# Rounding in two pieces, an earlier layout of unit 1, and feed-forward mixes over the raw weights, in an attention and feed-forward block on eight cores

## The edit

- `lo` is now two subtractions (`c` 0 and 1), each of one of the two planes of `parts`, about a step apart; only the second one signals.
- Unit 1 is split partly ahead of the first slot, and its layout is issued at the end of step 2 instead of step 3 of unit 0: first all rounded parts, then the rests. The near layout of unit 0 starts after the first of two pieces of `hi`. The weights of unit 2 are split ahead of the first slot.
- Value products of later units (`v_first`) stand behind step 1 instead of step 0, and weight loads and splits stand at steps 4, 8 and 9 instead of 9, 10 and 11. `out_project(0, prev)` stands behind the first score tile of step 1 instead of behind the second one of step 0.
- The maxima are spread otherwise over the steps, those of unit 1 from step 4 instead of step 6.
- The feed-forward's mixes lie in the raw weights' buffers instead of the first value buffer, and start a step earlier.
- In the last unit the second output projection stands in the ending, ahead of the last scaling. The row of maxima of the last unit is placed by SP and not by ACT; `xb` is in four pieces.

```diff
@@ -150,7 +150,7 @@
         at[2, "a"] += far_row(u)
         if nxt < NP:
             at[2, "a"] += [("operands", dict(u=nxt, part=1)), ("operands_rest", dict(u=nxt))]
-        at[0, "b"] += out_project(0, prev)
+        at[1, "a"] += out_project(0, prev)
         at[1, "b"] += visit(prev, 9, 10, 11) + visit(u, 0) + acc(prev, 9, 10, 11) + acc(u, 1)
         at[3, "b"] += row_sums(1, prev)
         at[2, "b"] += out_project(1, prev)
@@ -158,7 +158,7 @@
         at[7, "a"] += out_project(3, prev)
     else:
         at[1, "b"] += visit(u, 0) + acc(u, 1)
-    at[0, "b"] += v_first
+    at[1, "c"] += v_first
     at[8, "b"] += v_second
     at[3, "b"] += visit(u, 1, 2) + acc(u, 2, 3)
     at[6, "b"] += visit(u, 3, 4, 5) + acc(u, 5, 6)
@@ -166,29 +166,32 @@
     if after < NP:
         at[2, "a" if u else "c"] += project(0, 0, after)
         at[3, "a"] += project(0, 1, after) + turn(0, after)
-        at[6, "c"] += split(0, after)
+        at[(6, "c") if u else (7, "a")] += split(0, after)[:2]
         at[7, "b"] += project(1, 0, after)
         at[8, "a"] += project(1, 1, after) + turn(1, after)
-        at[10, "c"] += split(1, after)
+        at[7, "b"] += split(0, after)[2:]
+        at[9, "c"] += split(1, after)[:2]
+        at[10, "c"] += split(1, after)[2:]
     if third < NP:
-        at[9, "a"] += [("wload", dict(u=third))]
-        at[11, "c"] += [("whi", dict(u=third)), ("wlo", dict(u=third))]
+        at[4, "c"] += [("wload", dict(u=third))]
+        at[8, "c"] += [("whi", dict(u=third))]
+        at[9, "a"] += [("wlo", dict(u=third))]
     if u % 2 and third < NP:
         at[3, "c"] += [("wvload", dict(u=third))]
-        at[10, "c"] += [("wvhi", dict(u=third)), ("wvlo", dict(u=third))]
+        at[8, "c"] += [("wvhi", dict(u=third))]
+        at[9, "a"] += [("wvlo", dict(u=third))]
     if u == 0:
-        at[0, "c"] += [("wvhi", dict(u=2)), ("wvlo", dict(u=2)), ("whi", dict(u=2)), ("wlo", dict(u=2))]
-        at[1, "c"] += split(0, 1)
-        at[2, "c"] += split(1, 1)
+        at[1, "c"] += split(1, 1)[:1]
+        at[2, "c"] += split(1, 1)[1:]
         for s, first, count in ((0, 8, 5), (1, 13, 5), (2, 18, 6)):
             at[s, "a"] += maxima(0, first, count // 2)
             at[s, "b"] += maxima(0, first + count // 2, count - count // 2)
         for s in range(4):
             at[s + 2, "c"] += values(s, 2)
         at[3, "a"] = far_row(0) + at[3, "a"]
-        at[3, "c"] += [("operands", dict(u=1, part=h)) for h in range(2)] + [("operands_rest", dict(u=1))]
+        at[2, "c"] += [("operands", dict(u=1, part=h)) for h in range(2)] + [("operands_rest", dict(u=1))]
     if nxt < NP:
-        counts = (0, 0, 0, 0, 3, 3, 2, 2, 1, 3, 3, 3) if u else (0, 0, 0, 0, 0, 0, 3, 4, 1, 4, 4, 4)
+        counts = (0, 0, 0, 0, 4, 3, 2, 2, 2, 3, 2, 2)
         done = 0
         for s, count in enumerate(counts):
             mine = maxima(nxt, done, count)
...
         at[3, "c"] += [("bo", {})]
-        at[4, "c"] += [("xb", {})]
+        for q, (s, place) in enumerate(((4, "c"), (5, "a"), (5, "b"), (5, "c"))):
+            at[s, place] += [("xb", dict(q=q))]
     if u == NP - 3:
+        at[11, "a"] += ffn(0, "xsum")
         at[11, "c"] += [("ffw", {})]
     if u == NP - 2:
-        for f, s in enumerate((0, 4, 8, 11)):
+        for f, s in ((1, 4), (2, 8), (3, 11)):
             at[s, "a"] += ffn(f, "xsum")
-    for f, first in enumerate((1, 7, 13, 17)):
-        for kind, part, behind, place in (("ffs", 1, 0, "a"), ("ffs", 0, 0, "b"), ("ffx", 1, 1, "a"), ("ffx", 0, 1, "c"), ("ffk", 0, 2, "b"),
+    for f, first in enumerate((0, 6, 12, 17)):
+        for kind, part, behind, place in (("ffs", 1, 0, "b"), ("ffs", 0, 0, "c"), ("ffx", 1, 1, "a"), ("ffx", 0, 1, "c"), ("ffk", 0, 2, "b"),
                                           ("ffr", 0, 3, "a"), ("ffe", 0, 4, "a"), ("ffd", 0, 4, "c"), ("ffg", 0, 5, "b"), ("ffv", 0, 6, "a")):
             s = first + behind - STEPS * (u - NP + 2)
             if 0 <= s < STEPS:
                 at[s, place] += [(kind, dict(f=f, part=part))]
     if u == NP - 1:
-        at[10, "c"] += out_project(0, u) + out_project(1, u) + [("store", dict(k=k)) for k in range(2)]
+        at[10, "c"] += out_project(0, u) + [("store", dict(k=0))]
     ev = []
     for s in range(STEPS):
         first, second = qk(u, s)
@@ -231,18 +236,19 @@
     ev += [("ln", dict(half=1)), ("wvhi", dict(u=0)), ("wvlo", dict(u=0)), ("whi", dict(u=1)), ("wlo", dict(u=1)), ("warm", dict(k=4))]
     ev += project(0, 0, 0) + project(0, 1, 0) + turn(0, 0)
     ev += [("xt", dict(half=1, c=c)) for c in range(CK)]
-    ev += values(0, 0) + hi(0, 0) + [("near_operands", {})] + values(1, 0) + lo(0, 0)
-    ev += [("near_rest", {}), ("wload", dict(u=2)), ("wvload", dict(u=2))]
+    ev += values(0, 0) + hi(0, 0) + [("wload", dict(u=2)), ("wvload", dict(u=2)), ("near_operands", {})] + values(1, 0) + lo(0, 0)
+    ev += [("near_rest", {})]
     ev += project(1, 0, 0) + project(1, 1, 0) + turn(1, 0) + project(0, 0, 1) + project(0, 1, 1)
     ev += turn(0, 1)[:1] + hi(1, 0) + turn(0, 1)[1:] + [("far_rounded", {})]
-    ev += maxima(0, 0, 4) + lo(1, 0) + maxima(0, 4, 4) + project(1, 0, 1) + [("mt", dict(far=0, u=0))] + [("far_rest", {}), ("far_operands", {})]
-    ev += project(1, 1, 1) + turn(1, 1) + values(2, 0) + values(3, 0)
+    ev += maxima(0, 0, 8) + lo(1, 0) + project(1, 0, 1) + [("mt", dict(far=0, u=0))] + [("far_rest", {}), ("far_operands", {})]
+    ev += project(1, 1, 1) + [("whi", dict(u=2))] + turn(1, 1) + [("wlo", dict(u=2))]
+    ev += values(2, 0) + values(3, 0) + split(0, 1) + [("wvhi", dict(u=2)), ("wvlo", dict(u=2))]
     return ev
 
 
 def ending():
     u = NP - 1
-    return visit(u, 9, 10, 11) + [("last_sum", {})] + [("last_norm", dict(q=q)) for q in range(2)] + \
+    return visit(u, 9, 10, 11) + [("last_sum", {})] + out_project(1, u) + [("store", dict(k=1))] + [("last_norm", dict(q=q)) for q in range(2)] + \
         [e for k in (2, 3) for e in out_project(k, u) + [("store", dict(k=k))]]
 
 
...
@@ -263,6 +269,11 @@
 def by_scalar(f):
 
     return f["u"] == 1 and f["half"] == 0
+
+
+def row_by_sync(e):
+
+    return (e.u, e.far) == (0, 0) or e.u == NP - 1
 
 
 def signals(kind, f):
...
@@ -276,8 +287,8 @@
     elif kind in ("whi", "wlo"):
         s.update({"w_hi_ready" if kind == "whi" else "w_lo_ready": 1})
     s.update({
-        "hi": dict(hi_ready=1),
-        "lo": dict(lo_ready=1),
+        "hi": dict(hi_ready=1, hi_first=int(f.get("u") == 0 and f.get("half") == 0)),
+        "lo": dict(lo_ready=f.get("c", 0)),
         "operands": {"operands_second" if f.get("part") else "operands_first": 16 * Q_DMAS},
         "operands_rest": dict(operands_lo=16 * LO_DMAS),
         "near_operands": dict(near_hi=16 * 8),
...
@@ -439,7 +450,7 @@
         wr_sb, wk_sb, wvf_sb = (t.rearrange("p (c d) -> p c d", c=CK) for t in (cos_sb[:, 0:HALF], cos_sb[:, HALF:T], sin_sb[:, 0:HALF]))
         below = sin_sb[:, HALF:T]
         xT = rope[:, :, :].rearrange("p (c s) t -> p c (s t)", c=CK)
-        mixed = v_sb[0][:, 0:4, :].rearrange("p (m c) t -> p m c t", m=2)
+        mixed = (w_raw[:, :, :, :].rearrange("p c s t -> p c (s t)"), wv_raw[:, :, :])
         relu, gate = (v_sb[0][:, i:i + 2, :].rearrange("p t d -> p (t d)") for i in (4, 6))
 
         def turned_in(e):
...
@@ -491,9 +502,9 @@
                 eng.wait_ge(S["operands_second"], 16 * Q_DMAS * u)
                 eng.wait_ge(S["operands_lo"], 16 * LO_DMAS * u)
 
-        def lay_out_near(dma, h):
-
-            for part in range(2):
+        def lay_out_near(dma, part):
+
+            for h in range(2):
...
@@ -747,9 +758,15 @@
             def do_hi(e):
                 if by_scalar(dict(u=e.u, half=e.half)):
                     act.wait_ge(S["turned_alone"], 6)
+                elif (e.u, e.half) == (0, 0):
+                    act.wait_ge(S["turned_first"], 1)
+                    A(parts[:, 0, 0:HALF], rope[:, 0, :], ACT.Copy).then_inc(S["hi_first"], 1)
+                    act.wait_ge(S["turned"], 1)
+                    A(parts[:, 1, 0:HALF], rope[:, 2, :], ACT.Copy).then_inc(S["hi_ready"], 1)
+                    return
                 else:
                     act.wait_ge(S["turned"], e.before("turned"))
-                if e.u == 0:
+                if e.u == 0 and e.half == 1:
                     act.wait_ge(S["turned_first"], e.before("turned_first"))
                 wait_parts_read(act, e)
                 A(parts[:, 0:2, HALF * e.half:HALF * e.half + HALF], turned_in(e)[:, 0:4:2, :], ACT.Copy).then_inc(S["hi_ready"], 1)
...
                     act.wait_ge(S["row_far" if e.far else "row_near"], 32 * e.u)
                 A(mrow[e.far][:, :], g[0:8, 0:P], ACT.Copy, scale=-1.0).then_inc(S["mrow_copied"], 1)
-                if e.u > 0:
+                if not row_by_sync(e):
                     act.wait_ge(S["mrow_copied"], e.after("mrow_copied"))
                     place_row(act.dma_start, e)
 
             def do_ffs(e):
```

(45 more changed lines are left out.)

## The program it belongs to

```python
xn = layernorm(x)                                   # x: (8, 1024, 256), no gain or offset
# attention, 16 heads of 64
proj = xn @ W_in.T + b_in                           # W_in: (3072, 256); q, k, v of 1024 each
q, k = rope(q), rope(k)
att = softmax(where(causal, q @ k.T / 8, -inf))
attn = (att @ v) @ W_out.T + b_out                  # W_out: (256, 1024)
# feed-forward
x_prev = xn shifted by one position, zeros first
xr = mu_r * xn + (1 - mu_r) * x_prev
xk = mu_k * xn + (1 - mu_k) * x_prev
ffn = sigmoid(xr @ W_r) * (square(relu(xk @ W_k)) @ W_v)
out = x + attn + ffn
```

## The kernel as it stood

| | before |
|---|---|
| median of 3 runs | 391.73 us (388.61 to 403.95) |
| the profiled execution's own time | 387.24 us |
| its span on the slowest core | 385.2 us |
| spans of the eight cores | 379.2 to 385.2 us |
| PE, matmuls | 352.5 us busy (92%) |
| DVE | 234.9 us busy (61%) |
| ACT | 165.0 us busy (43%) |
| POOL | 265.6 us busy (69%) |
| PE's longest wait (for DVE's maxima) | 3.0 us |
| PE's last wait (for DVE's last scaling, L964) | 1.5 us |
| an addition of an output projection on DVE (L973), mean | 687 ns |
| mean granted TensorE clock, slowest core | 0.973 |

### Profiler output for the unedited kernel

One profiled execution on the slowest core, in us unless ns is written; L12 is line 12 of the kernel. 1 busy time (PEld: TensorE's weight loads), 2 busy tenths in 40 slices (PEclk: granted clock), 3 DMA queues, 4 the chain that ended last, 5 costly groups with the idle time before them and its releaser, 6 DMA issues. The chain is left out here.

```text
span 385.2 us, 6028 instructions; the slowest of 8 cores (379.2 to 385.2 us)
## 1 busy us (share of the span) xinstructions
PE 352.5 (92%) x1714; PEld 237.6 (62%) x1714; DVE 234.9 (61%) x527; ACT 165.0 (43%) x330; POOL 265.6 (69%) x352
## 2 busy tenths in 40 slices
PE   7987899689999899999999999899997999988995
PEld 3756578355665656766666567576754665746762
DVE  3875770369566745685568457837766167774352
ACT  2531524244445245543644354425453255646351
POOL 7648629567878577877788678766796747592670
PEclk9998899999999899999999999989999799999999
DMA  7868109604920491029403930193029500000011
GB/s 196 227 145 194 45 10 221 128 2 113 214 58 0 106 222 30 2 65 216 102 4 72 218 67 0 25 225 81 2 82 222 108 1 2 1 0 0 2 44 65
DMA packets 18671, 33.89 MB, mean 88 GB/s; under 512 B 4048, under 2 KB 11216, under 8 KB 18640
## 3 DMA queue, kind: packets, MB, share of 16 engines
q1 hardware_dynamic: 17616, 32.28, 36.5%
q10 hardware_dynamic: 1024, 1.24, 1.4%
HBM read 7.22 MB, written 1.05 MB: 21 GB/s over the span
## 5 line engine op out<-in xcount | busy, mean ns | idle before, releaser
L1109 POOL TENSOR_TENSOR acc_sb<-acc_sb,p_sb 128x512 f32<-128x512 f32 (+3 forms) x154 | 149.2, 1001 | 24.4 <-PE y_ps L641 24.4
L836 ACT ACTIVATE p_sb<-st_ps 128x512 f32<-128x512 f32 (+3 forms) x160 | 72.6, 467 | 100.6 <-PE st_ps L628 87.1
L627 PE MATMUL st_ps<-q,k 128*128 128x512 f32 (+1 forms) x192 | 75.8, 395 | 7.3 <-ACT p_sb L836 5.8
L987 DVE CUSTOM_DVE_ANT_0 masked<-g_ps,mask_b 128x256 bf16<-128x256 f32 (+3 forms) x128 | 61.9, 501 | 29.4 <-PE g_ps L607 29.2
L607 PE MATMUL g_ps<-k,q 128*128 128x384 f32 (+3 forms) x192 | 65.3, 382 | 11.5 <-DVE far_max L987 3.3
L1096 POOL TENSOR_SCALAR_AFFINE_SELECT p_sb<-p_sb 128x128 f32<-128x128 f32 x112 | 37.4, 354 | 47.8 <-ACT p_sb L836 47.3
L628 PE MATMUL st_ps<-q,k 65*128 65x512 f32 (+1 forms) x192 | 67.4, 351 | 0.0
L641 PE MATMUL y_ps<-p_sb,v 128*64 128x512 f32 (+3 forms) x320 | 58.4, 478 | 1.4 <-POOL p_sb L1096 1.4
L607 PEld LDWEIGHTS g_ps<-k,q 128*128 128x128 f32 (+1 forms) x192 | 35.1, 190 | 38.1 <-issue 13.6
L991 DVE TENSOR_REDUCE far_low<-g_ps 128x1 f32<-128x384 f32 (+1 forms) x64 | 41.7, 652 | 22.3 <-PE g_ps L607 22.1
L627 PEld LDWEIGHTS st_ps<-q,k 128*128 128x128 f32 x192 | 36.5, 190 | 24.6 <-ACT p_sb L836 11.3
(11 more groups left out here) (108 smaller groups left out, 528.2 us busy)
## 6 DMA issues: line engine op xcount, KB each, us to landing
k<-parts SPq DMA_DIRECT2D x84, 128.0 KB, 4.0
q<-parts SPq DMA_DIRECT2D x28, 256.0 KB, 4.1
q<-parts SPq DMA_DIRECT2D x32, 128.0 KB, 3.9
w_raw<-wqk SPq DMA_DIRECT2D x7, 256.0 KB, 4.2
out_acc<-x SPq DMA_DIRECT2D x4, 256.0 KB, 5.4
wv_raw<-wv SPq DMA_DIRECT2D x4, 256.0 KB, 5.0
wo_sb<-wo SPq DMA_DIRECT2D x1, 1024.0 KB, 7.3
k<-parts SPq DMA_DIRECT2D x16, 64.0 KB, 2.9
```

What stands on the lines that cost most here:

```text
L627: mm(st, k1[s][:, h, P * j:P * j + P], q_sb[s][:, 0, h, q], start=True, stop=False)
L836: A(probs(e.n), st_ps[e.n % 2][:, c0:HALF], ACT.Exp, scale=SCALE).then_inc(S["exp_done"], 1)
L987: ins = nc.vector.tensor_tensor_reduce(out=masked[:, e.before("max_done") % 2, 0:width], in0=g[:, 0:width], in1=mask_b[:, HALF - width:HAL ...
L1109: tt(a, a, probs(e.n), ALU.add).then_inc(S["acc_done"], 1)
```

## A guess before measuring

The prediction took PE as the limit, busy 352.5 of 385.2 us. Terms of 3.0 + 0.7 + 0.5 + 0.2 = 4.4 us led from 391.73 to 387.3 us, lowered to 386 us, range 379 to 392 us.

## On the chip

Change in run time: -3.3%.

The changed kernel took 378.6 us (median; 375.4 to 388.17) against 391.73 us; the ratio is 0.967, with a 95% interval of 0.961 to 0.973, so it is faster by 3.3%. In some runs, whatever the kernel, the cores of one die show a mean clock of 0.80 to 0.92 and take longer, so only undisturbed runs count in every ratio of this document and only undisturbed cores in every average over cores.

The account below looks back on a forecast made before the run.

Parts of the forecast that it names:

- from 130 to 340 us it idles 8.5 us in seven units, so little is to be won there: PE's idle time from 130 to 340 us, 8.5 us, taken as leaving little to win in that stretch.
- the term of 0.5 us: From 130 to 340 us: halved subtractions and maxima spread more evenly take about 0.5 of PE's 8.5 us idle.
- the change leaves its matmuls as they are: PE, busy 352.5 of 385.2 us, keeps its matmuls, so only its idle time and slow clock can be won.
- The wait of 3.0 us for unit 1's maxima: PE's one wait for DVE's maxima; laying unit 1 out a step earlier was to win back all 3.0 us.
- 0.7 us from the first layout, which starts after one of two pieces: First layout starts when one of two pieces is rounded, taking about 0.7 of PE's 2.2 us wait for DMAs.
- 0.2 us at the end, by a projection moved into PE's gap: At the end, one output projection fills PE's gap, but its 0.69 us DVE addition leaves only 0.2 us.
- the earlier feed-forward mixes: Feed-forward mixes start a step earlier; claimed to give nothing.
- The feared side: PE waits some 4 us at step 4 for unit 1's layout and early roundings cost 4.4 us, giving 395 us.
- one execution had been faster than the median: The profiled run before took 387.24 us, below the 391.73 us median, so 386 us was expected instead of 387.3.

## Review

### Why the prediction was wrong

The main cause of the outcome: the change took 10.9 us off each core (slow clock stretches taken off), where the prediction's terms came to 4.4 us. Of the 10.9 us, 6.0 us were won in units 1 to 5, by another order of work at the boundary between two units; 3.6 us came from unit 0 with what stands ahead of it, and 1.3 us from the last two units and the end. With the slots of units 1 to 7 put back and the rest left changed, units 1 to 5 took 192.3 us, as before the change (192.6 us), against 186.6 us in the changed kernel, so the 6.0 us are the slots' own. About 4 us of the 6.0 come from two moved lines, an output projection and the value products of later units.

- **The step that failed: "from 130 to 340 us it idles 8.5 us in seven units, so little is to be won there", and from it the term of 0.5 us.** Units 1 to 5 gave 6.0 us. The prediction took PE's idle time as a ceiling and its busy time as fixed ("the change leaves its matmuls as they are"). The matmuls did stay, 1714 of them, but their busy time fell from 352.5 to 346.8 us, as much as the idle time did (5.8 us). In the kernel before, a pair of maxima at the end of unit 4, behind DVE's backlog, took 0.82 us to the start of the next row and the pair ahead of it 0.41 us, with no idle time shown in either place. The reading of the stretch was also off: a unit takes some 38 to 43 us there, so 210 us hold little more than five units and not seven.
- **Which parts of the slots did it was not seen either.** The prediction counted halved subtractions and spread maxima, and gave no term to the moved output projection and value products. Moving these two lines alone took 4.3 us off units 1 to 5 on four cores, and 1.5 us on two others on which one subtraction of rests on DVE was held up for 3.8 or 4.8 us; added last, the two lines were worth 4.0 us. Spreading the maxima and splitting the weights earlier took off 0.8 us alone. Both together took off 5.1 us, their sum. The subtractions in two pieces cost 2.2 us alone, and gave 1.2 us beside the maxima and weights moved and 0.8 us beside all the rest.
- **How the moved lines work.** 2.3 us of their gain lie in steps 3 to 5, and the traces show the way. Before, ACT's copy of the value products stood ahead of the exponentials of step 1. In units 2 and 4 its buffer was still being read by the last value products of the unit before: in unit 4 of the slowest core ACT waited 5.48 us for these, POOL sat idle 4.53 us for the exponentials behind the copy, and PE waited 0.44 us for POOL's masks at step 3. With the two lines moved that last wait is gone, and steps 3 to 5 of units 2 and 4 fell from 9.1 to 8.1 us each. The other 2.0 us lie in steps 0 to 2. There PE had come in step 0 to the output projection, which needs a bank of the ring, while DVE, which frees the banks, was still at the maxima, the rests and the weights of the unit just ended; the two score tiles of step 1 stood behind that. That this is where the 2.0 us come from is argued from the order and not isolated. PE's idle time does not show it: at the end of unit 4 most cores had 0.56 us of it before and 0.70 us in the changed kernel.
- **The wait of 3.0 us for unit 1's maxima: right.** In the changed kernel it is 0.2 us, and ACT's 5.8 us wait for the DMAs that read `parts` is gone. Steps 3 to 11 of unit 0, where it lay, took 35.1 us before and 31.6 us after, 3.5 us for a forecast of 3.0. Layout, roundings and maxima of unit 0 were not run apart from each other, so it is read from the waits, and not isolated, that the earlier layout did it.
- **0.7 us from the first layout, which starts after one of two pieces: missed.** PE waited 2.7 us for these DMAs instead of 2.2, and had a new wait of 2.9 us for DVE ahead of the far maxima of unit 0. The work up to the first scores took 1.0 us more and steps 0 to 2 of unit 0 1.1 us less: nothing is left of it.
- **0.2 us at the end, by a projection moved into PE's gap: right in size.** PE's last wait fell from 1.5 to 1.2 us. But the last two units gained 1.3 us in all, where the prediction gave the earlier feed-forward mixes nothing; 1.9 us of gain stayed there with the slots put back, so it is of the feed-forward, the row of maxima placed by SP, or the ending. Which of them was not tried.
- **The feared side, a wait of 4 us at step 4 for unit 1's layout and 4.4 us for the roundings ahead of the first scores: it did not come.** From 60 to 75 us PE was busy for 15.00 of 15 us. The work up to the first scores took 1.0 us more, and steps 0 to 2 gave it back.
- **From the sum to the forecast.** The terms gave 387.3 us, and the forecast went 1.3 us lower because one execution had been faster than the median; that took it nearer to the result without a cause of its own.

A rule for the rests fits their length: the Trainium skill, "VectorE: DVE Perf Modes", in its section on the TRN2 errata, puts an fp32 addition of two tensors in SBUF at (N + 151) / 0.96 ns, which makes an estimate of 1224 ns for 1024 elements and 691 ns for 512. The trace agrees to 1% for the subtractions with no GpSimd instruction beside them: the shortest took 1215 ns whole and 684 ns in a piece.

### What to carry to other kernels

On the engine that is 92% busy, idle time is no ceiling for what a better order can give: compare how long the same row takes in two places, and the same unit's length between two kernels, before a term is called small. Where two units of a pipeline meet, see what the engine that frees the buffers still has queued, and put the jobs that need its buffers behind work that doesn't. See also what stands in each engine's order behind a job that has to wait for a buffer: here a copy that was not urgent held back exponentials that were. Look at every core before a mean is taken, as two odd cores of six made a sum look like an interaction. And a change can cost alone and pay beside another: the pieces went from +2.2 us to -1.2 us.

### What the runs showed of the hardware

The same subtraction of rests takes very different times, and PE feels it. (It has two inputs in SBUF and runs on DVE; POOL is GpSimd.) At the end of unit 4 in the kernel before it took 1.29 us on core 0, where PE then waited 0.39 us for DVE, and 2.07 us on core 2, where PE waited 1.19 us: the 0.8 us pass through whole. Over core 2 one of 128x1024 took 1215 to 2617 ns, and over the changed kernel's slowest core one of 128x512 took 684 to 1760 ns. DVE's groups of them, in the changed kernel and before (count, busy us, mean ns, idle before):

```profile
L967 DVE TENSOR_TENSOR parts<-rope,parts 128x512 fp32r<-128x512 f32 x30 | 31.9, 1073 | 2.2 <-ACT parts L772 1.5
```

Before:

```profile
L948 DVE TENSOR_TENSOR parts<-rope,parts 128x1024 fp32r<-128x1024 f32 x15 | 24.3, 1622 | 5.3 <-ACT parts L755 5.3
```

Cut in two, the rests cost DVE 31.9 us instead of 24.3. Two pieces at their shortest would be 2 x 684 = 1368 ns, 0.15 us over the whole one, but at their mean they are 2146 ns, 0.52 us over its mean of 1622.

What lengthens a rest is the work of GpSimd beside it. Over core 2 of the kernel before, the three rests with no GpSimd instruction beside them took 1.22 to 1.23 us. The five that started 0.47 or 0.48 us into a GpSimd accumulation of 1.27 us took 1.87 to 1.89 us, and a second accumulation that started while they ran took 2.27 to 2.28 us. Their excess of some 0.65 us over the shortest rest is the remainder of the first accumulation less 0.14 us. Several GpSimd instructions can also pass in a row before the rest goes through, as at the end of unit 4 of core 2:

```profile
245.81 2.07 DVE L948 TENSOR_TENSOR parts<-rope,parts 128x1024 fp32r<-128x1024 f32 x1
```

```profile
245.78 1.01 POOL L1096 TENSOR_SCALAR_AFFINE_SELECT p_sb<-p_sb 128x128 f32<-128x128 f32 x4
```

On core 0 the second of four masks is stretched instead and the rest takes 1.29 us. The longest case is the 4.83 us of core 0 with the two lines of PE's order moved alone: GpSimd's instructions ran on without a gap until 3.75 us into it, and the excess over the shortest rest is 3.6 us. The Trainium skill, "SBUF — State Buffer", in its section "SBUF: two separate sides", tells of a pair of ports shared by VectorE with two SBUF inputs and a GpSimd instruction that reads SBUF: whichever starts first has it for the whole instruction. The traces agree that one holds the other up as a whole, as the times of 1.87 and 2.27 us above show; the one that waits does not always have the next turn. No run here took GpSimd's work away.

The clock was also not where it would be looked for. From 20 to 40 us the granted clock of the slowest core fell from 0.91 to 0.83 with the change, and a stretch of 3.4 us at half clock near 129 us, on seven of the eight cores before, was gone; in all the slow stretches took nearly as much as before.
